# Gate scaling behind the third block's sums, and the second quantisation's steps one slot later each

**Trace summary.** How to read it: one execution, slowest core, us unless ns; L and a number is a source line. 1 busy time by engine, 2 the same in 40 slices (tenths; PEclk the granted TensorE clock), 3 DMA queues, 4 the chain that set the end, 5 groups by cost and what they waited for, 6 DMA issues and landing times.

```text
span 311.8 us, 5146 instructions; the slowest of 8 cores (304.6 to 311.8 us)
## 1 busy us (share of the span) xinstructions
PE 283.7 (91%) x2032; PEld 210.7 (68%) x2032; DVE 249.0 (80%) x346; ACT 164.9 (53%) x207; POOL 126.2 (40%) x107
## 2 busy tenths in 40 slices
PE   7999779999799998699999998898999999797986
PEld 6788667884333332234599998787889999695554
DVE  2699548999829799967666998998976779999993
ACT  2631301212678859599677332453757634657561
POOL 2358300001047749312645954424100666685500
PEclk9999979999959999899999999999999999999999
DMA  6999999999973024736000603300000000000002
GB/s 173 268 310 147 177 160 179 189 273 348 346 300 106 0 68 138 268 138 266 2 0 2 259 13 135 135 2 0 0 3 2 2 1 2 2 2 0 35 1 101
DMA packets 14167, 35.49 MB, mean 114 GB/s; under 512 B 1760, under 2 KB 2656, under 8 KB 12864
## 3 DMA queue, kind: packets, MB, share of 16 engines
q1 hardware_dynamic: 13488, 34.05, 39.2%
q0 software_dynamic: 656, 1.11, 1.2%
HBM read 29.07 MB, written 1.05 MB: 97 GB/s over the span
## 4 chain that ended last, share of the span: by engine, by line
PE 56%; DVE 27%; issue 7%; ACT 4%; POOL 3%; DMA 2%; SPq 0%; DVEq 0%; ACTq 0%
PE ps L695 7%; DVE negmax L1255 5%; PE ps L566 4%; PE ps L509 4%; PE ps L597 3%; PE ps L707 3%; PE ps L527 3%; PE ps L590 3%; PE ps L592 3%; PE ps L591 3%; PE ps L499 3%; PE ps L540 2%; PE ps L412 2%; PE ps L582 2%; PE ps L454 2%
## 5 line engine op out<-in xcount | busy, mean ns | idle before, releaser
L1255 DVE TENSOR_REDUCE negmax<-ps 128x2 f32<-128x1024 f32 x32 | 38.0, 1219 | 8.3 <-PE ps L509 6.9
L955 ACT ACTIVATE pt<-ps 128x1024 f32<-128x1024 f32 x32 | 31.0, 1023 | 10.4 <-PE ps L527 10.2
L509 PE MATMUL ps<-ks,qs 96*128 96x512 f32 x64 | 24.3, 465 | 4.3 <-issue 4.3
L527 PE MATMUL ps<-qs,ks 98*128 98x512 f32 x64 | 23.0, 472 | 3.4 <-ACT pt L955 1.7
L527 PEld LDWEIGHTS ps<-qs,ks 98*128 98x128 f32 x64 | 11.3, 208 | 21.1 <-ACT pt L955 15.5
L1689 POOL TENSOR_TENSOR psum<-pt,pt 128x1024 f32<-128x1024 f32 x4 | 10.1, 2519 | 26.9 <-ACT pt L955 13.7
L1002 ACT ACTIVATE sgate<-sg 128x512 f32<-128x512 f32 x16 | 10.0, 628 | 19.4 <-DVE sg L1391 19.3
L695 PE MATMUL ps<-fqT,up_w 128*128 128x128 bf16 x256 | 16.9, 219 | 3.0 <-DVE hid L1402 3.0
L1695 POOL DMA_DIRECT2D qs<-rows x4 | 2.4, 594 | 41.4 <-ACT rows L946 41.4
L707 PE MATMUL ps<-had_sb,hid 128*128 128x128 f32 x128 | 17.8, 282 | 1.1 <-ACT hx L1009 1.1
L540 PE MATMUL ps<-pt,vw 128*32 128x512 f32 x128 | 18.7, 659 | 0.0
(11 more groups left out here) (201 smaller groups left out, 812.1 us busy)
## 6 DMA issues: line engine op xcount, KB each, us to landing
wox_sb<-in_wox SPq DMA_DIRECT2D x8, 512.0 KB, 15.4
wst<-in_gateT SPq DMA_DIRECT2D x4, 1024.0 KB, 15.9
wst<-in_upT SPq DMA_DIRECT2D x4, 1024.0 KB, 6.0
wst<-in_downT SPq DMA_DIRECT2D x4, 1024.0 KB, 5.0
qs<-parts SPq DMA_DIRECT2D x24, 128.0 KB, 15.5
wuqT_sb<-in_wuqT SPq DMA_DIRECT2D x2, 768.0 KB, 17.5
ks<-parts SPq DMA_DIRECT2D x12, 128.0 KB, 13.1
xcur<-in_x SPq DMA_DIRECT2D x4, 256.0 KB, 4.9
```

The lines of the kernel that those rows point to most:

```text
L509: mm = pe.matmul(ps[:, b0 + u, :], qs[0:96, h + u, t * P:(t + 1) * P], ks[0:96, h // 2, :], start=True, stop=True)
L527: mm = pe.matmul(ps[:, b0 + u, :], ks[0:98, pair, kt * P:(kt + 1) * P], qs[0:98, 2 * pair + u, :], start=True, stop=True)
L955: act.activation(pt[j % 8][:, :], ps[:, b0:b0 + 2, :].rearrange("p b q -> p (b q)"), ACT.Exp, scale=SELF_SCALE).then_inc(sems["probs"], 1)
L1255: dve.tensor_reduce(negmax[:, t, h:h + 2], ps[:, b0:b0 + 2, :], AX.X, ALU.max, negate=True).then_inc(sems["smax"], 1)
```

**Starting point.**

- time, median of 2 runs: 314.65 us (312.35 and 316.94)
- profiled execution, its own time: 313.94 us
- its span, slowest of the 8 cores: 311.8 us (cores 304.6 to 311.8)
- mean granted TensorE clock of that core: 0.978
- TensorE busy: 283.7 us, 91%
- VectorE busy: 249.0 us, 80%
- ScalarE busy: 164.9 us, 53%
- GpSimd busy: 126.2 us, 40%
- chain that ended last: PE 56%, DVE 27%, issue 7%, ACT 4%, POOL 3%

**Task.**

```python
def act_quant(x):
    scale = 127.0 / jnp.clip(jnp.max(jnp.abs(x), axis=-1, keepdims=True), EPS)
    q = jnp.clip(jnp.round(x * scale), -128.0, 127.0) / scale
...
def weight_quant(w):
    scale = jnp.clip(jnp.mean(jnp.abs(w)), EPS)
    q = jnp.clip(jnp.round(w / scale), -1.0, 1.0) * scale
...
def h_bitlinear(x, w):
    return einsum('bsh,oh->bso', act_quant(fwht(x)), weight_quant(w))
...
gate = h_bitlinear(hidden_states, w_gate)
up = h_bitlinear(hidden_states, w_up)
return h_bitlinear(silu(gate) * up, w_down)
```

**Change tried.** On VectorE, the scaling of the second and third quarter of the gate weights moves: the second from behind the fifth call of `sum_probabilities` to behind the sixth, the third to ahead of the seventh. In the feed-forward loop `differences_across` moves from slot 3 of a block to slot 0 of the next, the first maximum from slot 0 to slot 1, and the second maximum and the scales from slot 1 to slot 2. On ScalarE `ffn_round2` moves from slot 2 to slot 3, `ffn_integers2` from slot 3 to slot 0 of the next block or behind the loop, and `ffn_int2T(0)` from slot 1 to slot 2. On TensorE the first down transposes move from slot 0 to slot 1 of the last block.

```diff
@@ -870,7 +870,7 @@
                     transposes_of_xn(8 + t + 2, FRONT_BANK[t + 2])
                 if g == 3 and t + 2 < NT:
                     ffn_rotate(t + 2)
-                if t == NT - 1 and g == 0:
+                if t == NT - 1 and g == 1:
                     ffn_down_transposes(0, (0, 1))
                 if n == FG * NT:
                     ffn_down(0)
@@ -1136,16 +1136,16 @@
                         copy_pair(t - 1, 1)
                     if 1 <= t < NT - 1:
                         ffn_round(t + 1)
+                    if t == NT - 1:
+                        ffn_integers2(0)
                 elif g == 1:
                     if t == 0:
                         ffn_intT(1)
+                elif g == 2:
                     if t == NT - 1:
                         ffn_int2T(0)
-                elif g == 2:
                     if t + 2 < NT:
                         ffn_xt(t + 2)
-                    if t >= 2:
-                        ffn_round2(t - 2)
                     if 1 <= t < NT - 1:
                         ffn_intT(t + 1)
                     if t == 0:
@@ -1153,10 +1153,11 @@
                 else:
                     copy_pair(t, 0)
                     if t >= 2:
-                        ffn_integers2(t - 2)
+                        ffn_round2(t - 2)
                     if t == 0:
                         rounded_signs(2, 3)
             copy_pair(NT - 1, 1)
+            ffn_integers2(1)
             ffn_int2T(1)
             for t in range(2, NT):
                 ffn_round2(t)
@@ -1514,11 +1515,13 @@
                     scaled(0, 0)
                 if n and n % 2 == 0:
                     normalise_heads(n // 2 - 1)
+                if n == 6:
+                    scaled(0, 2)
                 sum_probabilities(n)
                 if n < 4:
                     copy_outputs(4 + n)
-                else:
-                    scaled(0, n - 3)
+                elif n > 4:
+                    scaled(0, 2 * n - 9)
             normalise_heads(KC - 1)
             for t in range(NT):
                 dve.wait_ge(sems["wo_ps"], t + 1)
@@ -1580,22 +1583,24 @@
                     elif t < NT - 1:
                         ffn_scales(t + 1)
                     if t >= 2:
-                        ffn_maximum2(t - 2, 0)
+                        differences_across(t - 2)
                 elif g == 1:
                     if t:
                         pair(t - 1, 1)
                     if t >= 2:
-                        ffn_maximum2(t - 2, 1)
-                        ffn_scales2(t - 2)
+                        ffn_maximum2(t - 2, 0)
                 elif g == 2:
                     if t + 2 < NT:
                         ffn_xt_low(t + 2)
+                    if t >= 2:
+                        ffn_maximum2(t - 2, 1)
+                        ffn_scales2(t - 2)
                 else:
                     if t:
                         sums_across(t - 1)
-                        differences_across(t - 1)
                     pair(t, 0)
             hidden(NT - 1, FG - 1)
+            differences_across(2)
             ffn_maximum2(2, 0)
             ffn_maximum2(2, 1)
             ffn_scales2(2)
```

**Outcome.** Slower: a run takes 1.3% more time than it did.

The kernel became slower: 317.72 us (median of 11 runs) against 313.71 us (median of 10 on the same chips), a ratio of 1.013 with a 95% interval of 1.008 to 1.018. The profiled execution, not among the 11, took 320.56 us. Its slowest core spans 318.5 us, but that core was already about 6 us behind the others before the change acts (its second reciprocal of self-attention starts at 117.75 us, the median of the eight at 111.4).

What follows compares the result with a forecast made beforehand. Different engines were taken to bound the two places, VectorE the feed-forward part from the third row block. Feed-forward -1.85 us and attention +0.3 us gave -1.55 us: 314.65 - 1.55 = 313.1 us, range 310.0 to 316.0.

Steps and rivals of the forecast that it cites:

- VectorE's instructions keep their length: Feed-forward: VectorE's work from the third sums to the last output stays as long, so the end comes 1.85 us earlier.
- The waits of VectorE as the gain, 0.64 + 0.58 + 0.63 us: Feed-forward: two VectorE waits for GpSimd before sums and one for TensorE before a pair all close, gaining 1.85 us.
- TensorE's own stalls there cost nothing beyond that.: Feed-forward from the third row block: TensorE waits for VectorE, and its stalls add nothing to the 1.85 us gain.
- Attention, +0.3 us: Attention: TensorE's shorter wait, ScalarE's late signs and the third scaling delaying the last two exponentials net to 0.3 us lost.
- TensorE's wait for the sums: Attention: with the 3.39 us scaling gone from before the sums, this 2.94 us wait shrinks by about 2.0 us.
- the second signs on ScalarE: Attention: they wait for the moved scaling, 126.16 us becoming about 127.9; the 28th exponential moves from 128.07 to about 129.8.
- The last exponentials: Attention: the third scaling, now in front of the next sums, delays the last two exponentials by about 0.4 us.
- case for a slower kernel, 316 us: Late signs delay exponentials by 1.7 us; feed-forward waits reappear before GpSimd, whose butterfly awaits the later rounding: about 316 us.

**Why the prediction was wrong.**

The forecast was 313.1 us (range 310.0 to 316.0), 1.55 us faster than a time before of 314.65 us: 1.85 us gained in the feed-forward part, 0.3 us lost in attention. Measured were 317.72 us against 313.71. The change stayed within 2%, which had a chance of 0.92, but it went the other way and past the range. Several steps of the sum failed, and the main one is the first.

**VectorE's instructions keep their length.** The forecast said that "VectorE's work from the third sums to the last output stays as long as it is", and its sum took every VectorE instruction of the feed-forward loop as unchanged by the move. This was the wrong step. The change moves the 128x1024 float32 differences, which have both inputs in SBUF, from a time when GpSimd is idle, right behind the sums, to a time just behind a pair, when GpSimd's butterfly has started. Three of them then take 2.26, 1.69 and 1.92 us instead of 1.22, and each stretches one instruction of GpSimd from 1.27 to 2.26 us; the butterflies sum to 38.6 us instead of 35.7. **This overlap, with the clock loss described below, is the main cause of the slowdown.** With the feed-forward part alone and the differences put back behind their sums, the time from the first sums to the end fell from 56.7 to 53.5 us (54.5 before the change) and the kernel by 3.5 us. Of these 3.2 us of the trace, 2.1 are the overlap and 1.1 the clock. With nothing but the differences moved in the kernel before, it rose to 58.5 us and the kernel got 1.3% slower. The Trainium skill has this rule in "SBUF — State Buffer", section "Who interferes with whom": a VectorE instruction with two SBUF inputs contends with a GpSimd instruction that reads SBUF, and the port pair that they share is an exclusive lock. Its section "Terms" says that the lock is held for the full instruction. By that rule, the traces agree: each waits for the end of the other, and the reductions and the operations with one PSUM input beside the butterfly keep their 1.2 and 0.68 us. The trace of the kernel before carried the warning: in attention the same kind of operation took 2.70 us beside GpSimd's adds and 1.21 us alone. The forecast counted on such a meeting in attention, but not in the feed-forward part.

**The waits of VectorE as the gain, 0.64 + 0.58 + 0.63 us.** The forecast took as gained the whole of three idle times of VectorE, two before the sums and one before a pair. The mechanism was right, its size was not. Without the overlap the later maxima, scales and rounding gained 1.0 us by the trace, not 1.85. When VectorE's waits are filled, GpSimd becomes the limit of a block. VectorE's sums, differences and pair take 3.6 us until the first butterfly starts, and two butterflies follow back to back in 10.1 us. That is 13.8 us, the measured stretch from the second to the third sums (13.82 us). The forecast took the sum of idle times on one engine and did not lay the second engine's chain beside it.

**"TensorE's own stalls there cost nothing beyond that."** TensorE's stream came out earlier relative to VectorE, and it then waited 2.77 us instead of 0.59 for the last integers. In seven of eight cores the granted clock then fell to 0.50, the 1.2 GHz level, within the last stage, which took 14.41 us as a median instead of 13.31. With 11 matmuls of ones in that wait the stage took 13.31 us in all cores. So 1.1 us of the loss is TensorE at a lower clock. The wait belongs to the moved differences: with them put back it was 1.27 us, and no core lost anything. The Trainium skill's "TensorE: Matmul & The Clock Gate", section "What's actually happening", says that the clock depends on how busy TensorE has been. The granted clock in the rows agrees as far as it fell only behind the longer waits; cores with the same wait of 2.77 us still fell on both sides, seven and one.

**Attention, +0.3 us.** The direction was right; it cost 1.37 us by the traces, 1.1 us when tried alone. The forecast had TensorE's wait for the sums shrink by 2.0 us; it shrank by 1.1. It saw that the second signs on ScalarE wait for the moved scaling in front of an exponential, and put the delay at 1.7 us. It was 2.5: measured from the second reciprocal, the signs began at 10.05 us before and 12.58 after. The scaling used to stand there alone, in 3.39 us; now an add of 3.22 us, held up by GpSimd, one of 1.23 us and then the scaling of 1.28 us stand there. The last exponentials came only about 0.4 us later, as forecast, but they did not bound the end. TensorE's chain behind the late exponential did: its two waits of 1.81 and 2.32 us are 1.2 us more than the one of 2.94 us before, which is nearly the whole loss. With the second and third signs moved behind the exponentials the stretch was back at 23.8 us.

The forecast's case for a slower kernel, 316 us, named the late signs on ScalarE and a butterfly that waits for the late rounding. The late signs happened. The late rounding held a butterfly up once, by 0.4 us, and is not what costs: with the rounding late and the differences in place, the stretch from the first sums to the end was 1.0 us shorter than before, and the kernel's time was not above that of the kernel before (ratio 0.998, 0.994 to 1.001).

What stays open: with attention changed alone, the kernel's time rose by 3.7 us with a wide interval. The trace accounts for 1.1 of it, and that execution was itself only 1.1 us slower; in two of the others a single core ended 2 to 3 us behind the next one, for a reason that no trace shows.

**What to carry to other kernels.**

Before moving an elementwise operation of VectorE with two inputs in SBUF, look at what GpSimd does at the new place; an operation that is cheap where it stands can hold up both engines (here by up to 1.0 us each, for one meeting). Filling an engine's idle time is worth at most what the next engine's chain leaves: lay that chain, end to end, beside the idle times before summing them. And an in-order engine that takes a late input in front of critical work passes the lateness on, however unimportant its own result is.

**What the runs showed of the hardware that was not expected.**

- One met instruction costs both sides. The same difference took 1.22, 1.32, 1.69, 1.92 or 2.26 us, by how much was left of the GpSimd instruction that it met, and GpSimd's next one took 2.26 instead of 1.27 us in every such case.
- A wait of TensorE of 1.50 us was followed by a lower clock in some cores: with only the differences moved, five of eight took 14.9 us for the last stage and three took 13.3. Behind a wait of 2.77 us it was seven of eight cores in the full change and six of eight with the feed-forward part alone; behind 1.27 and 0.59 us none. Cores of one run with the same wait fell on both sides.
